# Softmax attention on one NeuronCore: the products with the values in two groups per pair of steps instead of four

## The chip, the core and the metric

The kernel runs on one core of a Trainium2 chip. The metric is the device time of one execution in microseconds. A core has a matrix engine (TensorE, PE in the rows; its weight loads are listed apart as PEld), VectorE (DVE), ScalarE (ACT), GpSimd (POOL) and SyncE (SP), which here issues DMAs. Each works through its own queue in order; they wait for each other by semaphores. PSUM, where matmuls put their results, has eight banks of 128 partitions x 512 fp32 values.

## What is computed

Four layers follow each other on x of shape (16, 512, 128): causal softmax attention, a mixture-of-experts feed-forward, a linear attention, and the feed-forward again. The change touches the first alone:

```python
def _L0_attn_a_ref(x, W, b):            # x is the layer-normed input, B, T, C = 16, 512, 128
    qkv = jnp.einsum('btc,oc->bto', x, W) + b
    q, k, v = jnp.split(qkv, 3, axis=-1)         # H = 16 heads of D = 8
    ...
    att = jnp.einsum('bhtd,bhsd->bhts', q, k) / math.sqrt(D)
    att = jnp.where(causal, att, -jnp.inf)
    att = jax.nn.softmax(att, axis=-1)
    y = jnp.einsum('bhts,bhsd->bhtd', att, v)
    return y.transpose(0, 2, 1, 3).reshape(B, T, C)
```

## The kernel before

**Tiling.** A batch has 16 heads; half a batch, 8 heads, is a unit (32 in all), two heads are a pair (128), four heads a quad (64). The 512 tokens of a head are cut into four blocks of 128. Scores are computed twice: once as rows, to find each row's maximum, and once as columns (keys on the partitions) with the maximum folded in, to be exponentiated. Causality leaves out the blocks above the diagonal.

**Steps.** Every engine runs the same loop over steps s from -19 to 131 (L345); `falls` (L348) says which unit of work an item does in a step. In step s TensorE makes the row scores of pair s + 7 and the column scores of pair s. Each in five tiles n = 0 to 4, alternating: the rows of tile n, then the columns of tile n.

- `rows_tile` (L659; matmuls at L654 and a masking matmul at L656) fills bank `ps_max[n % 3]`: 512 columns for n = 0 and 2, 384 + 128 for n = 1 and 3, twice 256 for n = 4. It waits at L667 until VectorE has reduced what the bank held: for tile 1 that is tile 4 of the step before, for tile 3 it is tile 0, for tile 4 it is tile 1. VectorE's reductions are `reduce_tile` (L564, L567 and L569, L558).
- `cols_tile` (L683, matmuls at L680) fills one of two banks `ps_exp` and waits at L690 for the exp two tiles back. ScalarE's exp (L487) writes `probs`.
- When all five exps of a pair are there, GpSimd puts zeros above the diagonal (L438, L441).
- `times_values` (L706, matmuls at L716) multiplies the probabilities of a quad by its values. Block j covers keys 128 j to 128 j + 127 and so 512 - 128 j query columns. Each of the quad's four heads uses 32 output columns of the array, so the four matmuls of a block stand in four column tiles side by side. Everything is fp32, which the trace shows as two records per matmul: eight records per block. All blocks add up in one bank, `ps_pv`. Block 0 waits for the mask (L710) and for the bank to be copied out (L714); block 2 (`LAST_TILE`) signals `pv_done`.
- Quad q is handled in steps 2q + 2 and 2q + 3. The table `VALUES_AT` (L703) says behind which tile of the even and of the odd step each block stands: block 0 behind tile 2 and block 3 behind tile 4 of the even step, block 1 behind tile 2 and block 2 behind tile 4 of the odd one.

**Work that comes at some steps** (s modulo 8): on TensorE the value projection (L738) at 4 behind tile 0, transposes of the normed input (L747) at 1 behind tile 1, transposes of the output (L757) at 3 and 7 behind tile 3 and ahead of the block that stands there, transposes of the maxima (L770) at the end of 1 and 5, and the query and key projections (L781) at the end of 1 and 2. On ScalarE: the copy of the products (`y_cols`, L518, waits for `pv_done`) and then the copy of the maxima (`max_rows`, L529) at the end of 1 and 5; the DMA of the maxima (L492) behind the first exp of 2 and 6; the copies of the projections (L499, L508, L511, L523) at 1, 2 and 3. On VectorE: the cutting of the maxima (L580 to L590) at 1 and 5, layer-norm statistics at 5, layer norm (L625) behind tiles 1 to 4 of 7, values (L639) at 4, and the normalisation (L541, L544) behind tile 4 of 3 and 7.

Of the kernel before, what the change touches and what calls it, by code (L numbers as in the profile page):

```python
# [45 lines left out]
def upto(i, per, const):  # L46


    value = i * per + const
    return max(value, 0) if isinstance(i, int) else value  # L50
# [216 lines left out]
def emit_softmax_attention(nc, g, a, src):  # L267
# [15 lines left out]
    with ExitStack() as ctx:  # L283
# [64 lines left out]
        def falls(i, s, every, offset, count):  # L348

            if (s - offset) % every:  # L350
                return None
            n = (s - offset) // every
            if isinstance(i, int) and not 0 <= i * (16 // every) + n < count:
                return None
            return n
# [4 lines left out]
        with nc.Block() as block:  # L360
# [290 lines left out]
            def _(pe):  # L651
# [7 lines left out]
                def rows_tile(i, p, n):  # L659

                    k, u = p % 4, p // 4
                    qs, ks = q_stack[u % 4], k_stack[u % 4]
                    if k == 0 and n == 0:
                        pe.wait_ge(stacked[u % 2], upto(i, 2 * 16 * STACK_DMAS, 16 * STACK_DMAS * (u // 2 + 1)))
                    bank = ps_max[n % 3]

                    pe.wait_ge(rows_reduced, upto(i, 2 * PP * 16, 2 * (PP * p + (-1, 0, -2, 1, 2)[n])))  # L667
                    if n == PP - 1:
                        rows(qs, ks, bank, 0, ORDER[2 * k], 1)
                        last = rows(qs, ks, bank, 256, ORDER[2 * k + 1], 1)  # L670
                    elif n % 2 == 0:
                        last = rows(qs, ks, bank, 0, ORDER[2 * k + n // 2], 3)
                    else:
                        rows(qs, ks, bank, 0, ORDER[2 * k + n // 2], 2)
                        last = rows(qs, ks, bank, 384, ORDER[2 * k + n // 2], 0)
                    last.then_inc(rows_scored, 1)
# [6 lines left out]
                def cols_tile(i, p, n):  # L683

                    k, u = p % 4, p // 4
                    qs, ks = q_stack[u % 4], k_stack[u % 4]
                    if k == 0 and n == 0:
                        pe.wait_ge(max_stacked[u % 2], upto(i, 32, 16 * (u // 2 + 1)))

                    pe.wait_ge(exp_done, upto(i, PP * 16, PP * p + n - 1))  # L690
                    bank = ps_exp[(p + n) % 2]
                    if n == PP - 1:
                        cols(qs, ks, bank, 0, ORDER[2 * k], 2)
                        last = cols(qs, ks, bank, 256, ORDER[2 * k + 1], 2)
                    elif n % 2 == 0:
                        last = cols(qs, ks, bank, 0, ORDER[2 * k + n // 2], 0)
                    else:
                        cols(qs, ks, bank, 0, ORDER[2 * k + n // 2], 1)
                        last = cols(qs, ks, bank, 384, ORDER[2 * k + n // 2], 3)
                    last.then_inc(cols_scored, 1)  # L700


                VALUES_AT = {(0, 2): 0, (0, 4): 3, (1, 2): 1, (1, 4): 2}  # L703
                LAST_TILE = 2

                def times_values(i, quad, j):  # L706

                    b, r, f = quad // 4, quad % 2, quad // 2 % 2
                    if j == 0:
                        pe.wait_ge(masked, upto(i, 32, 4 * quad + 4))  # L710
                        pe.wait_ge(v_aug_done, upto(i, 4, 2 * b + 2))
                        if r == 0:

                            pe.wait_ge(y_cols_done, upto(i, 4, quad // 2))  # L714
                    for c in range(4):
                        last = pe.matmul(ps_pv[32 * c:32 * c + 32, 128 * j:T],  # L716
                                         v_aug[b % 2][:, j, HL * f + 2 * c + r, :],
                                         probs[:, quad % 2, c, COLS[j]:COLS[j] + T - 128 * j],
                                         start=(r == 0 and j == 0), stop=(r == 1 and j == LAST_TILE),
                                         skip_group_check=True)  # L720
                    if j == LAST_TILE:
                        last.then_inc(pv_done, 1)

                def step(i, s):

                    later, now = falls(i, s, 1, -AHEAD, NP), falls(i, s, 1, 0, NP)
                    for n in range(PP):
                        if later is not None:
                            rows_tile(i, later, n)
                        if now is not None:  # L730
                            cols_tile(i, now, n)
                        b = falls(i, s, 8, -4, NB)
                        if n == 0 and b is not None:

                            k_read = upto(i, 8, 4 * b + 8)
                            pe.wait_ge(qk_full_done, min(k_read, 4 * NB) if isinstance(i, int) else k_read)
                            for j in range(TILES):
                                last = pe.matmul(ps_build[:, 128 * j:128 * j + 128], xn_t[:, b % 2, 128 * j:128 * j + 128],  # L738
                                                 g.weights_t[:, 4, :], start=True, stop=True)
                            last.then_inc(v_done, 1)  # L740
                        b = falls(i, s, 8, -15, NB)
                        if n == 1 and b is not None:
                            pe.wait_ge(xn_done, upto(i, 2, b + 1))

                            pe.wait_ge(v_aug_done, upto(i, 4, 2 * b - 2))
                            for j in range(TILES):
                                last = pe.transpose(ps_build[:, 128 * j:128 * j + 128], xn[:, j, :], g.ident[:, :])  # L747
                            last.then_inc(xn_turned, 1)
                        u = falls(i, s, 4, 7, NU)
                        if n == 3 and u is not None:  # L750
                            pe.wait_ge(y_cols_done, upto(i, 4, u + 1))

                            turned = upto(i, 4, u + 3)
                            pe.wait_ge(max_rows_done, min(turned, NU) if isinstance(i, int) else turned)
                            pe.wait_ge(y_norm_done, upto(i, 4, u))
                            for j in range(TILES):
                                last = pe.transpose(ps_turn[:, 128 * j:128 * j + 128], y_cols[:, 128 * j:128 * j + 128],  # L757
                                                    g.ident[:, :])
                            last.then_inc(y_turned, 1)
                        quad = falls(i, s - (s % 2), 2, 2, NP // 2)  # L760
                        if quad is not None and (s % 2, n) in VALUES_AT:
                            times_values(i, quad, VALUES_AT[s % 2, n])
                    u = falls(i, s, 4, -3, NU)
                    if u is not None:

                        pe.wait_ge(max_step, upto(i, 16, 4 * u + 4))

                        pe.wait_ge(y_norm_done, upto(i, 4, u - 2))
                        for j in range(TILES):
                            last = pe.transpose(turn_bf[0:PARTS * HL, 128 * j:128 * j + 128],  # L770
                                                max_parts[:, j].rearrange("p n h -> p (n h)"), g.ident_bf[:, :])
                        last.then_inc(max_turned, 1)
                    for n in range(2):
                        b = falls(i, s, 8, -15 + n, NB)
                        if b is not None:
                            if n == 0:
                                pe.wait_ge(xn_t_done, upto(i, 2, b + 1))
                            else:

                                pe.wait_ge(qk_full_done, upto(i, 8, 4 * b + 2))  # L780
                            pe.matmul(ps_build[:, :], g.weights_t[:, n, :], xn_t[:, b % 2, :], start=True, stop=True)\  # L781
                                .then_inc(qk_done, 1)

                run(pe, step)


# [828 lines left out]
```

## Time and profile before

| | |
|---|---|
| median of three runs | 1738.99 us (1738.43 to 1739.25) |
| the profiled execution | 1738.0 us, span in the trace 1735.8 us |
| TensorE busy | 1629.0 us, 94% of the span |
| VectorE busy | 1200.3 us, 69% |
| ScalarE busy | 926.7 us, 53% |
| GpSimd busy | 368.6 us, 21% |

The softmax attention lies between about 50 and 710 us of the span; from about 100 to 670 us both kinds of tiles run. Times in the rows are microseconds from the start of the span. A matmul's record begins when it starts to stream, and its end is modelled with the drain behind it: the next matmul starts before that end, so lengths of work on TensorE are read from start to start.

### The profile page before, as it was taken

What the parts mean: (1) busy time and instruction counts of PE and PEld (TensorE: products, weight loads), DVE (VectorE), ACT (ScalarE), POOL (GpSimd) and SP (SyncE); (2) the same over time, 40 slices, a digit from 0 to 9 for tenths busy, and PEclk for the clock granted to TensorE, in tenths of its full rate; (3) what the DMA queues carried; (4) which work ended last, traced back from release to release, by engine and by line L of the source; (5) the groups of instructions that cost most, each with busy time, mean ns of one, the idle gap of its engine ahead of it and who ended that gap; (6) DMA issues with size and microseconds to landing.
All of it is one profiled execution on the core that took longest, in us unless ns stands there. A gap on an engine that the chain in (4) does not pass through costs nothing. (4 is left out here: it accounts for less than half of the span.)

```text
span 1735.8 us, 41717 instructions
## 1 busy us (share of the span) xinstructions
PE 1629.0 (94%) x15789; PEld 1004.4 (58%) x15789; DVE 1200.3 (69%) x3119; ACT 926.7 (53%) x1458; POOL 368.6 (21%) x525
## 2 busy tenths in 40 slices
PE   1599999999999999699999799999999996999999
PEld 1355555555555554366666467777777775566665
DVE  5578777888888775477777455656565654777775
ACT  1167777777777777344443255555555552344443
POOL 5134444444444433200001000000000001000000
PEclk9789999999999999899999899999999998899999
DMA  3734444444444450000000000000000000000000
GB/s 59 141 71 65 64 66 61 61 64 64 67 59 66 64 64 6 1 1 0 0 0 0 1 2 2 2 2 2 2 2 3 2 2 2 1 25 0 24 24 25
DMA packets 59405, 50.74 MB, mean 29 GB/s; under 512 B 8019, under 2 KB 57702, under 8 KB 59238
## 3 DMA queue, kind: packets, MB, share of 16 engines
q1 hardware_dynamic: 57696, 47.36, 17.5%
q8 instruction: 113, 1.85, 0.5%
q10 hardware_dynamic: 1542, 1.08, 0.4%
q14 instruction: 54, 0.44, 0.1%
HBM read 5.68 MB, written 4.19 MB: 6 GB/s over the span
## 5 line engine op out<-in xcount | busy, mean ns | idle before, releaser
L487 ACT ACTIVATE probs<-ps_exp 128x512 f32<-128x512 f32 x640 | 367.1, 598 | 169.7 <-PE ps_exp L680 160.1
L654 PE MATMUL ps_max<-k_stack,q_stack 96*128 96x512 bf16 (+3 forms) x1024 | 275.6, 310 | 38.3 <-DMA k_stack<-parts 26.9
L1298 DVE TENSOR_TENSOR l_attn<-l_ps_attn,causal 128x1024 f32<-128x1024 f32 x128 | 156.8, 1225 | 167.5 <-PE l_ps_attn L1396 167.4
L680 PE MATMUL ps_exp<-q_stack,k_stack 99*128 99x512 bf16 (+3 forms) x1024 | 246.2, 302 | 4.6 <-ACT probs L487 3.3
L564 DVE TENSOR_REDUCE row_max<-ps_max 128x1 f32<-128x512 f32 x256 | 174.7, 682 | 68.3 <-PE ps_max L656 68.2
L931 ACT ACTIVATE f_silu<-f_ps_gate 128x512 f32<-128x512 f32 x160 | 95.6, 598 | 230.8 <-PE f_ps_gate L1078 230.4
L654 PEld LDWEIGHTS ps_max<-k_stack,q_stack 96*128 96x128 bf16 x1024 | 101.4, 99 | 202.2 <-DVE row_max L569 51.9
L1064 PEld LDWEIGHTS f_ps_out<-w_down,f_hidden 128*128 128x128 f32 x1280 | 165.7, 192 | 55.5 <-issue 39.0
L656 PE MATMUL ps_max<-mask_neg,ident_bf 128*128 128x128 bf16 x1024 | 197.1, 224 | 0.0
L716 PE MATMUL ps_pv<-probs,v_aug 128*32 128x512 f32 (+3 forms) x2048 | 190.3, 444 | 1.6 <-POOL probs L441 1.5
L567 DVE TENSOR_REDUCE row_max<-ps_max 128x1 f32<-128x384 f32 x256 | 141.0, 551 | 58.6 <-PE ps_max L656 56.3
L1064 PE MATMUL f_ps_out<-w_down,f_hidden 128*128 128x128 f32 x1280 | 172.2, 278 | 2.5 <-DVE x_all L1005 2.5
L438 POOL TENSOR_SCALAR_AFFINE_SELECT probs<-probs 128x768 f32<-128x768 f32 x128 | 110.5, 863 | 289.7 <-ACT probs L487 289.7
L1078 PE MATMUL f_ps_gate<-f_xn_t,w_gate 128*128 128x512 f32 x320 | 170.6, 616 | 0.0
L1081 PE MATMUL f_ps_up<-f_xn_t,w_up 128*128 128x512 f32 x320 | 165.9, 600 | 0.0
L1396 PEld LDWEIGHTS l_ps_attn<-l_query_feat,l_key_feat 64*128 64x128 f32 x2048 | 124.2, 187 | 50.2 <-DVE l_attn L1298 27.8
L1396 PE MATMUL l_ps_attn<-l_query_feat,l_key_feat 64*128 64x128 f32 x2048 | 148.7, 285 | 1.4 <-DVE l_attn L1298 1.4
L1028 DVE TENSOR_TENSOR f_gated<-f_ps_up,f_silu 128x512 f32<-128x512 f32 x128 | 88.5, 692 | 64.3 <-ACT f_silu L931 32.7
L680 PEld LDWEIGHTS ps_exp<-q_stack,k_stack 99*128 99x128 bf16 x1024 | 85.1, 98 | 56.8 <-ACT probs L487 34.1
L1037 DVE TENSOR_TENSOR f_hidden<-f_ps_coef,f_gated 128x512 f32<-128x512 f32 x128 | 88.3, 690 | 38.4 <-PE f_ps_coef L1100 28.2
L656 PEld LDWEIGHTS ps_max<-mask_neg,ident_bf 128*128 128x128 bf16 x1024 | 102.7, 100 | 18.3 <-issue 10.4
L1081 PEld LDWEIGHTS f_ps_up<-f_xn_t,w_up 128*128 128x128 f32 x320 | 62.1, 194 | 79.0 <-issue 65.4
(163 smaller groups left out, 2430.1 us busy)
## 6 DMA issues: line engine op xcount, KB each, us to landing
q_stack<-parts SPq DMA_DIRECT2D x288, 64.0 KB
k_stack<-parts SPq DMA_DIRECT2D x288, 64.0 KB
out_x<-x_all SPq DMA_DIRECT2D x3, 1024.0 KB, 5.1
x_all<-in_L_attn_a_x SPq DMA_DIRECT2D x1, 768.0 KB, 4.8
q_stack<-max_rows ACTq DMA_DIRECT2D x32, 24.0 KB
out_x<-x_all SPq DMA_DIRECT2D x1, 512.0 KB, 3.2
out_x<-x_all SPq DMA_DIRECT2D x2, 256.0 KB, 3.1
x_all<-in_L_attn_a_x ACTq DMA_DIRECT2D x1, 256.0 KB, 3.0
```

The source lines that it names most:

```text
L487: act.activation(dst, src, ACT.Exp, scale=SCALE).then_inc(exp_done, 1)
L564: dve.tensor_reduce(row_max[:, u % 2, 3, hl:hl + 1], bank[:, :], axis=AX.X, op=ALU.max)\
L567: dve.tensor_reduce(row_max[:, u % 2, 2, hl:hl + 1], bank[:, 0:384], axis=AX.X, op=ALU.max).then_inc(rows_reduced, 1)
L654: pe.matmul(bank[:, col:col + 128 * (j + 1)], qs[0:KROWS, hl, 128 * j:128 * j + 128], ks[0:KROWS, hl, 0:128 * (j + 1)], start=True, stop=F ...
L656: return pe.matmul(bank[:, col + 128 * j:col + 128 * (j + 1)], g.ident_bf[:, :], g.mask_neg[:, :], start=False, stop=True)
L680: return pe.matmul(bank[:, col:col + T - 128 * j], ks[0:MROWS, hl, 128 * j:128 * j + 128], qs[0:MROWS, hl, 128 * j:T], start=True, stop=True)
L716: last = pe.matmul(ps_pv[32 * c:32 * c + 32, 128 * j:T], v_aug[b % 2][:, j, HL * f + 2 * c + r, :], probs[:, quad % 2, c, COLS[j]:COLS[j] ...
L1064: last = pe.matmul(ps_out[:, 128 * j:128 * j + 128], hidden[:, n, 128 * j:128 * j + 128], g.w_down[:, n, :], start=(n == 0 and j == 0), st ...
L1078: pe.matmul(ps_gate[par][:, :], g.w_gate[:, n, :], xt, start=True, stop=True)\
L1081: pe.matmul(ps_up[par][:, :], g.w_up[:, n, :], xt, start=True, stop=True)\
L1298: dve.tensor_tensor(attn[:, u % 2, k].rearrange("p r j t -> p (r j) t"), ps_attn[:, :, :].rearrange("p r (j t) -> p (r j) t", j=TILES), g. ...
L1396: last = pe.matmul(ps_attn[:, r, 128 * j:128 * j + 128], key_feat[at, u % 2, k, 128 * j:128 * j + 128], query_feat[at, u % 2, k, 128 * j:1 ...
```

## The change

Blocks 0 and 3 of a quad now both stand behind tile 3 of the even step, and blocks 1 and 2 behind tile 3 of the odd step. The instructions themselves, their operands and their waits are the same.

```diff
-                VALUES_AT = {(0, 2): 0, (0, 4): 3, (1, 2): 1, (1, 4): 2}
+                VALUES_AT = {(0, 3): (0, 3), (1, 3): (1, 2)}
...
                         quad = falls(i, s - (s % 2), 2, 2, NP // 2)
-                        if quad is not None and (s % 2, n) in VALUES_AT:
-                            times_values(i, quad, VALUES_AT[s % 2, n])
+                        if quad is not None:
+                            for j in VALUES_AT.get((s % 2, n), ()):
+                                times_values(i, quad, j)
```

On TensorE, an even step before, from the columns of tile 2 to those of tile 3 (`ps_exp`), with the rows of tile 3 (`ps_max`) and block 0 (`ps_pv`):

```order
L680 MATMUL ps_exp<-q_stack,k_stack 128x512
L716 MATMUL ps_pv<-probs,v_aug 32x512 x4
L654 MATMUL ps_max<-k_stack,q_stack 128x384
L656 MATMUL ps_max<-mask_neg,ident_bf 128x128
L654 MATMUL ps_max<-k_stack,q_stack 128x128
L656 MATMUL ps_max<-mask_neg,ident_bf 128x128
L680 MATMUL ps_exp<-q_stack,k_stack 128x384
L680 MATMUL ps_exp<-q_stack,k_stack 128x128
```

The same place now:

```order
L680 MATMUL ps_exp<-q_stack,k_stack 128x512
L654 MATMUL ps_max<-k_stack,q_stack 128x384
L656 MATMUL ps_max<-mask_neg,ident_bf 128x128
L654 MATMUL ps_max<-k_stack,q_stack 128x128
L656 MATMUL ps_max<-mask_neg,ident_bf 128x128
L680 MATMUL ps_exp<-q_stack,k_stack 128x384
L680 MATMUL ps_exp<-q_stack,k_stack 128x128
L716 MATMUL ps_pv<-probs,v_aug 32x512 x4
L716 MATMUL ps_pv<-probs,v_aug 32x128 x4
```

Block 0 moved behind tile 3, and block 3 (128 columns) came up to it from behind tile 4.

On TensorE, the end of an odd step whose number is 5 modulo 8, before: the columns of tile 4, block 2, the transposes of the maxima (`ps_turn`), and the first tile of the next step:

```order
L680 MATMUL ps_exp<-q_stack,k_stack 128x256 x2
L716 MATMUL ps_pv<-probs,v_aug 32x256 x4
L770 MATMUL ps_turn<-ident_bf,max_parts 24x128 x4
L654 MATMUL ps_max<-k_stack,q_stack 128x512
L656 MATMUL ps_max<-mask_neg,ident_bf 128x128
L680 MATMUL ps_exp<-q_stack,k_stack 128x512
```

The same place now:

```order
L680 MATMUL ps_exp<-q_stack,k_stack 128x256 x2
L771 MATMUL ps_turn<-ident_bf,max_parts 24x128 x4
L654 MATMUL ps_max<-k_stack,q_stack 128x512
L656 MATMUL ps_max<-mask_neg,ident_bf 128x128
L680 MATMUL ps_exp<-q_stack,k_stack 128x512
```

Block 2 has left this place; the transposes follow the columns of tile 4, and nothing of `ps_pv` stands any more between the rows of tile 4 and the rows of the next step. From L761 on, line numbers of the changed kernel are one higher. The order on the other engines is the same.

## Rows read from the trace of the kernel before

**Rows 1.** Busy time in windows, and the mask's group between 150 and 640 us.

```profile
core 0: us, PE busy (x) PEld busy (x) DVE busy (x) ACT busy (x) POOL busy (x), PEclk, DMA share, GB/s
306.00:345.00 39.00, 39.00 (x356) 20.27 (x354) 31.46 (x83) 28.63 (x52) 17.11 (x25) 1.00 0.48 64
...
L438 POOL TENSOR_SCALAR_AFFINE_SELECT probs<-probs 128x768 f32<-128x768 f32 x101 | 87.2, 863 | 210.4 <-ACT probs L487 210.4
```

**Rows 2.** Timeline of TensorE, an even step: start, length, line, operation, count.

```profile
324.34 0.39 PE L654 MATMUL ps_max<-k_stack,q_stack 96*128 96x512 bf16 x1
...
324.62 0.38 PE L680 MATMUL ps_exp<-q_stack,k_stack 99*128 99x512 bf16 x1
324.84 0.33 PE L654 MATMUL ps_max<-k_stack,q_stack 96*128 96x384 bf16 x1
...
325.40 0.38 PE L654 MATMUL ps_max<-k_stack,q_stack 96*128 96x512 bf16 x1
...
325.75 0.39 PE L680 MATMUL ps_exp<-q_stack,k_stack 99*128 99x512 bf16 x1
326.07 1.07 PE L716 MATMUL ps_pv<-probs,v_aug 128*32 128x512 f32 x8
327.07 0.34 PE L654 MATMUL ps_max<-k_stack,q_stack 96*128 96x384 bf16 x1
...
327.42 0.38 PE L680 MATMUL ps_exp<-q_stack,k_stack 99*128 99x384 bf16 x2
327.64 0.27 PE L654 MATMUL ps_max<-k_stack,q_stack 96*128 96x256 bf16 x1
...
327.98 0.38 PE L680 MATMUL ps_exp<-q_stack,k_stack 99*128 99x256 bf16 x2
```

**Rows 3.** Timeline of TensorE, the last quad's four blocks.

```profile
703.96 2.36 PE L716 MATMUL ps_pv<-probs,v_aug 128*32 128x512 f32 x32 [1.50 <-POOL probs L441]
```

**Rows 4.** Timeline of TensorE around the transposes of the maxima, lead-in and step 5.

```profile
99.69 0.38 PE L680 MATMUL ps_exp<-q_stack,k_stack 99*128 99x256 bf16 x2
...
100.00 0.39 PE L770 MATMUL ps_turn<-ident_bf,max_parts 128*24 128x128 bf16 x4
...
353.24 0.64 PE L716 MATMUL ps_pv<-probs,v_aug 128*32 128x256 f32 x8
353.81 0.39 PE L770 MATMUL ps_turn<-ident_bf,max_parts 128*24 128x128 bf16 x4
354.14 0.39 PE L654 MATMUL ps_max<-k_stack,q_stack 96*128 96x512 bf16 x1
```

**Rows 5.** Timeline of VectorE: tile 3, then tiles 4 and 0 out of step 7.

```profile
327.62 0.56 DVE L567 TENSOR_REDUCE row_max<-ps_max 128x1 f32<-128x384 f32 x1 [0.37 <-PE ps_max L656]
...
362.53 0.69 DVE L558 TENSOR_REDUCE row_max<-ps_max 128x2 f32<-128x512 f32 x1
...
364.12 0.68 DVE L564 TENSOR_REDUCE row_max<-ps_max 128x1 f32<-128x512 f32 x1
```

**Rows 6.** Timeline of the lead-in, where a row tile waits for a reduction.

```profile
53.16 0.69 DVE L564 TENSOR_REDUCE row_max<-ps_max 128x1 f32<-128x512 f32 x1 [0.52 <-PE ps_max L656]
...
53.91 0.34 PE L654 MATMUL ps_max<-k_stack,q_stack 96*128 96x384 bf16 x1 [0.24 <-DVE row_max L564]
```

**Rows 7.** Timeline of ScalarE: exps of rows 2's step, then steps 5 and 6.

```profile
325.10 0.60 ACT L487 ACTIVATE probs<-ps_exp 128x512 f32<-128x512 f32 x1 [0.63 <-PE ps_exp L680]
...
327.84 0.60 ACT L487 ACTIVATE probs<-ps_exp 128x512 f32<-128x512 f32 x1 [1.06 <-PE ps_exp L680]
...
353.95 0.60 ACT L518 ACTIVATE y_cols<-ps_pv 128x512 f32<-128x512 f32 x1
354.44 0.57 ACT L529 ACTIVATE max_rows<-ps_turn 24x512 bf16<-24x512 bf16 x1
354.92 0.58 ACT L487 ACTIVATE probs<-ps_exp 128x512 f32<-128x512 f32 x1
...
355.82 1.08 ACT L487 ACTIVATE probs<-ps_exp 128x512 f32<-128x512 f32 x2 [0.32 <-issue]
```

## The prediction

> **What bounds the kernel now.** I read the stage that the change touches, softmax attention, first by busy time. A stretch of 39 us in its middle has TensorE busy for 39.00 us at a granted clock of 1.00, VectorE for 31.5 us and ScalarE for 28.6 us [rows 1]. TensorE has no idle time, the others have 20 to 27%. The mask on GpSimd runs once per step and counts 101 in the 490 us from 150 to 640 [rows 1]: a step takes 4.85 us, a pattern of eight steps 38.8 us. The order of TensorE's work then shows where its time goes in one step [rows 2]. I write R0 to R4 for the score tiles that VectorE reduces (L654, L656), C0 to C4 for those that ScalarE exponentiates (L680), V for a group of L716. The pitch is R to C 0.28 us for tiles 0 and 2, 0.34 for 1, 3 and 4, and C to the next R 0.22; R0 to R1 is 0.50, R1 to R2 0.56 [rows 2]. The one wait in these rows is C2, 0.35 behind R2 instead of 0.28. It is ScalarE's: the exp of C0 runs from 325.10 to 325.70 and C2 starts at 325.75 [rows 7, 2]. So TensorE sets the time, and ScalarE touches it by 0.07 us in some steps.
>
> **What a group costs, and what a merge saves.** C2 starts at 325.75, streams 512 columns (0.21 us, as C0 to R1 shows), and the V behind it starts at 326.07, 0.10 late. From there to R3 are 1.00 us [rows 2]. The block of 256 columns takes 0.57 from its start to the next instruction (353.24 to 353.81) [rows 4]; the 256 columns between the two are worth 0.43, so of the 1.00 some 0.85 is streaming and 0.15 is fixed. A group thus costs 0.25 us beyond its streaming. The end of the stage shows groups without other work between: all four blocks of the last quad, 32 records, take 2.36 us [rows 3], with the drain of the last pass in it. Their streaming is that of 1280 columns, 5 x 0.427 = 2.13 us; the block of 256 columns counts 0.64 from start to modelled end, but hands over after 0.57 [rows 4], so 0.07 of the 2.36 overlaps what would follow. 2.36 - 0.07 - 2.13 = 0.16 for four blocks, where one alone has 0.15. A boundary inside a group is nearly free and **each merge saves 0.24 us**. Sixteen groups in eight steps become eight: 8 x 0.24 = 1.92 us.
>
> Part goes back. The transposes of the maxima (L770), twice in eight steps, stood right behind a V and now stand behind C4. Between L680 and L770 the lead-in has 0.31 us for 0.21 of streaming, 0.10 of entry [rows 4]; leaving L770 costs 0.12 (353.81 to 354.14 for 0.21) and stays. In one of the two units the V ahead of it paid its full exit even so (0.57 us, rows 4), in the other it may have paid 0.10 less. Taken: 0.15 each, 0.30. TensorE's own work shrinks by **1.62 us in eight steps**, bounds 1.1 (boundary 0.06 dearer) and 1.7.
>
> The Trainium skill says otherwise of the boundary. Its page "TensorE: Matmul & The Clock Gate", section "The mechanism", has weight loads overlap running matmuls only where the row group differs, and all four column tiles here use all 128 rows. By that rule the next block's load would show at each boundary; the tail row speaks against it. It is a rival below.
>
> **What the two V groups covered.** R1 writes the bank that tile 4 of the step before used, so it waits for VectorE's reduction of that tile. R3 waits for tile 0 and R4 for tile 1 in the same way, and C(n) waits for the exp two tiles back. Before, a V stood between C4 and R0 and another between C2 and R3. Now the run C4, R0, C0, R1, C1, R2, C2, R3, C3 has no V in it, and one long V stands ahead of R4. Counting from R4 = 0: C4 at 0.34, R0 at 0.56, C0 at 0.84, R1 at 1.06, R2 at 1.62, R3 at 2.12.
>
> *VectorE.* A reduction starts 0.55 us behind its R when VectorE is free (327.07 to 327.62) [rows 2, 5], which after a V of 1.2 us it is. Tile 4's reduction takes 0.69 [rows 5], and in the lead-in, where TensorE does wait for VectorE, R3 starts 0.06 behind the end of such a reduction (53.85 to 53.91) [rows 6]. So R1 can start at 0.55 + 0.69 + 0.06 = 1.30 at the earliest instead of 1.06: **a wait of 0.24**. It shows where nothing else stands between C4 and R1. In steps numbered modulo 8, L781 (behind steps 1 and 2), L738 (in step 4) and L770 (behind 1 and 5) cover it; the runs out of steps 0, 4, 6 and 7 pay: 4 x 0.24 = 0.96. Whether 0.55 holds for tile 4 is not seen directly; before, its reductions were queued behind tile 3's. Bounds 0.50 and 0.65, that is 0.19 to 0.34 per run. In the run out of step 7 VectorE also does a normalisation and a slice of the layer norm between tiles 4 and 0: 1.59 us from one reduction's start to the next (362.53 to 364.12) [rows 5]. Tile 0 is then reduced at 0.55 + 1.59 + 0.68 = 2.82, R3 can start at 2.88, and R1's delay has brought it to 2.36: **0.52 more**. After step 3 the same normalisation has L738's work as cover. Sum 1.48.
>
> *ScalarE.* Out of step 5 its queue is exp of C4, copy of the products (L518), copy of the maxima (L529), exp of C0; they start 0.49, 0.49 and 0.48 us apart (353.95, 354.44, 354.92) [rows 7], with 0.49 taken from exp to copy as between the two copies. An exp starts 0.42 behind its C (327.42 to 327.84) [rows 2, 7]. So the exps fall at 0.76 for C4 and 2.22 for C0, which ends 2.82; C2 can start at 2.87. On TensorE L770 adds 0.10 + 0.22 + 0.10, so that C2 would stand at 1.90 + 0.42 = 2.32: **0.55**. The exp of C1 follows that of C0 by 0.90, since the DMA issue of the maxima stands between (354.92 to 355.82) [rows 7]: it starts at 3.12, ends 3.72, C3 can start at 3.77 and would stand at 2.87 + 0.22 + 0.34 = 3.43: **0.34**. Out of step 1 the same queue meets L781's microsecond, which covers C0; the DMA issue still puts exp C1 late, C3 waiting about 0.27 and C2 0.07. Some 0.01 at C3 in five other runs, 0.05. Sum 1.28. Before, three steps in eight had the 0.07 at C2: 0.22 comes off.
>
> GpSimd's mask of tile 4, which V waits for, ended well ahead and the first V of a quad moves one tile later, the run having the same length: nothing. The V's end moves from behind tile 4 to ahead of it, which frees L518 earlier; that is in the chain above.
>
> **The sum.** Eight steps: -1.62 + 1.48 + 1.28 - 0.22 = +0.92 us. About 14 such patterns run at full clock with both kinds of tiles: +12.9 us. Each wait was rounded up and the last pattern lacks the layer norm, so I take 12.5. The lead-in and the later stages don't change; in the tail, where no R tiles run, ScalarE sets the pace and two gaps become one, 0 +- 1.5 us. The profiled execution has 1738.0 us (span 1735.8), the median of the others 1738.99. 1738.0 + 12.5 = **1750.5 us**, 0.7% slower. With the bounds: VectorE's wait at 0.34 adds 5.6, at 0.19 takes off 2.8; the saving at 1.1 adds 7; half of ScalarE's term missing takes off 9. 1741 to 1758.
>
> **The rivals.** (A) *TensorE's saving stands whole*: the other engines have 20% and more idle, and before the change TensorE waits almost nowhere. Then 14.5 x -1.62 = -23.5, 1714.5 us. Against it: their idle time lies beside the Vs, and a tile's release is a latency, which an average share doesn't show. 7%. (B) *The other side*: the place is ScalarE's queue behind the odd steps. If L518 and L529 are done in the shade of the long V, the 1.28 falls away and eight steps come to -1.62 + 1.48 - 0.22 = -0.36: -5 us, 1733. The point from which it decides: all waits added, 1.62 + 0.22 = 1.84 us per eight steps; below it the new kernel is faster. For it: L518 no longer waits for a V behind C4. Against it: both stand behind the exp of C4, which comes only after that V. 8%. (C) *The weight loads show*. As a mechanism of this kernel, a load of 0.11 us stands open at each of the 8 boundaries, and the merge saves 0.13: +0.88 us in eight steps, 1763 us. This is what the Trainium skill's rule on row groups would bring. 3%. (D) The change not doing what it says: the order of TensorE's instructions has the two blocks adjacent in every step; nothing left for it but a surprise, 2%.
>
> **How the numbers follow.** My own case has 80%; 1741 to 1758 takes in its bounds, and what is left out is A, B and C. About 0.2%, 3.5 us, is what a measurement can tell from no change. Faster by more: A, B, together 14%. Within: between B and my case, 4%. Slower by more: 82%.
>
> **What would show it.** After the change L716's groups run as 16 records with one entry; R1 (L654, 384 columns) starts 0.06 behind a reduction's end (L558) in four steps of eight, and idle time of TensorE's loads ahead of L654 goes to VectorE; C2 and C3 out of step 5 stand right behind an exp. If R1 shows no wait, my VectorE term is wrong; if L529 ends before the exp of C0 is ready, ScalarE's is. VectorE's and ScalarE's busy time should not change.

## The result and the profile after

| | before | after |
|---|---|---|
| median | 1738.71 us (4 runs) | 1757.13 us (1755.96 to 1759.45, 4 runs) |
| ratio | 1 | 1.0111, 95% interval 1.0094 to 1.0129 |
| profiled execution | 1738.0 us, span 1735.8 | 1757.5 us, span 1755.3 |

The kernel is 1.1% slower. The forecast had the sign and two thirds of the size: 1750.5 us, 0.7%. Its mechanism held up to step 120 and failed in the steps behind it. Set against the median the forecast started from, the ratio gives 1758.3 us, just past the upper bound of 1758.

Busy time in the middle of the stage, in the same stretch as [rows 1]:

```profile
core 0: us, PE busy (x) PEld busy (x) DVE busy (x) ACT busy (x) POOL busy (x), PEclk, DMA share, GB/s
306.00:345.00 39.00, 37.52 (x350) 20.45 (x349) 31.32 (x82) 27.09 (x51) 16.22 (x24) 1.00 0.45 60
```

TensorE has idle time now (37.52 of 39.00), and it is still the engine with least of it. The clock is granted in full. The projection L738 comes once in eight steps; two of its groups, one pattern apart, in the trace after:

```profile
310.43 0.83 PE L738 MATMUL ps_build<-weights_t,xn_t 128*128 128x128 f32 x6
...
350.33 1.05 PE L738 MATMUL ps_build<-weights_t,xn_t 128*128 128x128 f32 x8
```

They are 39.90 us apart; the usual distance is 39.89 us after and 38.81 before. **A pattern of eight steps grew by 1.08 us**, where the prediction had 0.92.

**A merged group.** An even step and the start of the next, the counterpart of [rows 2]:

```profile
331.96 0.38 PE L680 MATMUL ps_exp<-q_stack,k_stack 99*128 99x384 bf16 x2
332.27 1.28 PE L716 MATMUL ps_pv<-probs,v_aug 128*32 128x512 f32 x16
333.49 0.28 PE L654 MATMUL ps_max<-k_stack,q_stack 96*128 96x256 bf16 x1
...
333.84 0.38 PE L680 MATMUL ps_exp<-q_stack,k_stack 99*128 99x256 bf16 x2
...
334.34 0.38 PE L680 MATMUL ps_exp<-q_stack,k_stack 99*128 99x512 bf16 x1
334.86 0.34 PE L654 MATMUL ps_max<-k_stack,q_stack 96*128 96x384 bf16 x1
```

Sixteen records now, and 1.22 us from their start to R4. 640 columns stream in 1.07, so the fixed part is 0.15, as for one block. The entry is 0.10 as before. The merge saves what was read. Then R1: C0 to R1 takes 0.52 where [rows 2] have 0.22.

**R1 waits for VectorE.** The same place on VectorE:

```profile
334.11 0.69 DVE L558 TENSOR_REDUCE row_max<-ps_max 128x2 f32<-128x512 f32 x1 [0.63 <-PE ps_max L656]
```

Tile 4's reduction starts 0.62 behind R4 (333.49) and ends at 334.80; R1 follows at 334.86, 0.06 later as in [rows 6]. R4 to R1 takes 1.37 instead of 1.06: a wait of 0.30. By the trace R0 to R1 is 0.80 instead of 0.50 in steps 0, 1, 5 and 7 of the pattern, four times, where the prediction put it.

**R3 of step 0.** VectorE out of step 7 (as in [rows 5]) and TensorE at R3:

```profile
369.19 0.69 DVE L558 TENSOR_REDUCE row_max<-ps_max 128x2 f32<-128x512 f32 x1 [0.69 <-PE ps_max L656]
...
370.44 0.42 DVE L544 TENSOR_TENSOR y_norm<-ps_turn,y_recip 128x256 f32<-128x256 f32 x1
370.78 0.68 DVE L564 TENSOR_REDUCE row_max<-ps_max 128x1 f32<-128x512 f32 x1
```

```profile
370.51 0.38 PE L654 MATMUL ps_max<-k_stack,q_stack 96*128 96x512 bf16 x1
...
371.52 0.34 PE L654 MATMUL ps_max<-k_stack,q_stack 96*128 96x384 bf16 x1 [0.35 <-DVE row_max L564]
```

R2 to R3 takes 1.01 instead of 0.50: 0.51 waited, against 0.52 forecast.

**Out of step 5.** ScalarE (as in [rows 7]) and TensorE:

```profile
359.27 0.60 ACT L487 ACTIVATE probs<-ps_exp 128x512 f32<-128x512 f32 x1 [1.28 <-PE ps_exp L680]
359.76 0.59 ACT L518 ACTIVATE y_cols<-ps_pv 128x512 f32<-128x512 f32 x1
360.24 0.57 ACT L529 ACTIVATE max_rows<-ps_turn 24x512 bf16<-24x512 bf16 x1
360.72 0.57 ACT L487 ACTIVATE probs<-ps_exp 128x512 f32<-128x512 f32 x1
```

```profile
358.85 0.38 PE L680 MATMUL ps_exp<-q_stack,k_stack 99*128 99x256 bf16 x2
359.45 0.39 PE L771 MATMUL ps_turn<-ident_bf,max_parts 128*24 128x128 bf16 x4 [0.21 <-DVE max_parts L590]
...
360.84 0.38 PE L654 MATMUL ps_max<-k_stack,q_stack 96*128 96x512 bf16 x1
...
361.35 0.39 PE L680 MATMUL ps_exp<-q_stack,k_stack 99*128 99x512 bf16 x1
361.57 0.33 PE L654 MATMUL ps_max<-k_stack,q_stack 96*128 96x384 bf16 x1
...
362.27 0.39 PE L680 MATMUL ps_exp<-q_stack,k_stack 99*128 99x384 bf16 x2 [0.20 <-ACT probs L487]
```

The four instructions on ScalarE start 0.48 to 0.49 us apart, exp C0 1.87 behind C4. C2 stands 0.51 behind R2 (0.23 too late) and C3 0.70 behind R3 (0.36 too late). L771 starts 0.60 behind C4 instead of 0.31: it waits for the last cut of the maxima (L590). In VectorE's queue three pieces of layer-norm statistics (L608), some 0.2 us each, stand ahead of it among the cuts; that they make it late is read from this order and was not tried. The three make 0.87 to 0.88 us, against 0.55 + 0.34 = 0.89 forecast: what TensorE loses at L771 it does not lose at C2 again.

Out of step 1, C2 and C3 waited 0.07 and 0.26 us, and five C2 or C3 about 0.01 each. All waits of a pattern: 4 x 0.30 + 0.51 + 0.87 + 0.33 + 0.06 = 2.97 us, against 2.76 forecast.

**The tail.** From step 121 on no row scores run. TensorE after, steps 124 and 125:

```profile
707.80 0.61 PE L680 MATMUL ps_exp<-q_stack,k_stack 99*128 99x256 bf16 x3
708.88 0.88 PE L680 MATMUL ps_exp<-q_stack,k_stack 99*128 99x384 bf16 x3 [0.47 <-ACT probs L487]
...
710.29 1.28 PE L716 MATMUL ps_pv<-probs,v_aug 128*32 128x384 f32 x16
711.51 0.61 PE L680 MATMUL ps_exp<-q_stack,k_stack 99*128 99x256 bf16 x3
```

C1, C2 and C3 all wait for an exp, each 0.5 to 0.9 us behind the tile ahead of it, and only then comes V: 3.7 us from C4 to C4. Before, step 125 had a V behind C2 and one behind C4:

```profile
691.43 0.88 PE L680 MATMUL ps_exp<-q_stack,k_stack 99*128 99x512 bf16 x3
...
694.72 0.85 PE L680 MATMUL ps_exp<-q_stack,k_stack 99*128 99x512 bf16 x3
```

From C0 to the next C0 that step takes 3.29 us, and step 124 ahead of it 3.65; after the change both take 3.70. ScalarE could do five exps in 2.5 us, but the exps of C3 and C4 now stand 1.53 us apart (710.40 and 711.93), since C4 comes only behind the long V. From C0 of step 120 to the end of the last exp it is 33.53 us against 30.08: **3.45 us**, where the prediction had 0 with 1.5 either way. Of these, 2.39 lie in steps 120 to 126. The other 1.06 lie in step 127, where the long V now stands ahead of C4 and so ahead of the last exp (3.92 us from C0 to C4 instead of 2.86).

**The account of the two profiled executions**: C0 of step 120 comes 14.8 us later, the tail adds 3.45, and behind the last copy of the products (L518) 1.3 us more go by. Sum 19.5. The 50 us behind that copy had a granted clock of 0.86 before and 0.80 after; but the kernel with rotated banks below also had 0.80 there and took 1028.9 us from the copy to the end, less than the 1029.4 of before. So the clock isn't shown to be the cause of the 1.3 us, and it stays open.

### The profile page after: what moved, and what is told of

It is laid out like the page before. It is cut to its first block and busy times, and to the rows that moved or that the text cites. A ratio compares the mean times of both kernels' runs of the same rounds, so it can differ in the third digit from the quotient of the medians.

```text
span 1755.3 us, 41717 instructions
## 1 busy us (share of the span) xinstructions
PE 1624.9 (93%) x15789; PEld 1015.2 (58%) x15789; DVE 1205.0 (69%) x3119; ACT 920.0 (52%) x1458; POOL 370.0 (21%) x525
## 3 DMA queue, kind: packets, MB, share of 16 engines
q10 hardware_dynamic: 1542, 1.08, 0.4%
## 5 line engine op out<-in xcount | busy, mean ns | idle before, releaser
L716 PE MATMUL ps_pv<-probs,v_aug 128*32 128x512 f32 (+3 forms) x2048 | 164.2, 438 | 2.1 <-POOL probs L441 2.1
L558 DVE TENSOR_REDUCE row_max<-ps_max 128x2 f32<-128x512 f32 x128 | 88.1, 688 | 97.7 <-PE ps_max L656 97.7
L680 PEld LDWEIGHTS ps_exp<-q_stack,k_stack 99*128 99x128 bf16 x1024 | 80.9, 98 | 68.0 <-ACT probs L487 36.8
```

The costliest lines, as they stand in the source:

```text
L680: return pe.matmul(bank[:, col:col + T - 128 * j], ks[0:MROWS, hl, 128 * j:128 * j + 128], qs[0:MROWS, hl, 128 * j:T], start=True, stop=True)
L716: last = pe.matmul(ps_pv[32 * c:32 * c + 32, 128 * j:T], v_aug[b % 2][:, j, HL * f + 2 * c + r, :], probs[:, quad % 2, c, COLS[j]:COLS[j] ...
```

## The experiments

The theories as the expectations name them. L: the loss is latency that the second V group had covered, at R1 and R3 for VectorE's reductions, at C2 and C3 for exps. M: a merged group itself costs. D: VectorE's rate, not one tile's latency, holds TensorE. Ratios are to the kernel before, run beside on the same chip, and the kernels are compared by them (0.1% is 1.7 us); "pattern" is the usual distance of L738's groups in the trace, 38.81 us before and 39.89 after the change.

**The price of a group.** The changed kernel, with the first half of R4 between the two blocks:

```diff
+                def first_half(i, p):
+                    u = p // 4
+                    pe.wait_ge(rows_reduced, upto(i, 2 * PP * 16, 2 * (PP * p + 2)))
+                    rows(q_stack[u % 4], k_stack[u % 4], ps_max[1], 0, ORDER[2 * (p % 4)], 1)
...
                     if n == PP - 1:
-                        rows(qs, ks, bank, 0, ORDER[2 * k], 1)
+                        if not 0 <= p - AHEAD - 2 < NP:
+                            rows(qs, ks, bank, 0, ORDER[2 * k], 1)
...
-                            for j in VALUES_AT.get((s % 2, n), ()):
+                            for m, j in enumerate(VALUES_AT.get((s % 2, n), ())):
+                                if m == 1 and later is not None:
+                                    first_half(i, later)
                                 times_values(i, quad, j)
```

> The changed kernel with each merged group cut in two by the first half of tile 4's row scores (one L654 of 256 columns and its L656), which follows anyway. The blocks stand where they are, VectorE and ScalarE get the same work, and the last instruction of R4 comes no later; the array only goes back to full width and out again once more per step. If a merge saves 0.24 us, as read from the trace, eight steps take 1.9 us more: some 27 us over the 125 steps that have it, 1784 us (1780 to 1788); the D waits at R1 count from the second half of R4 and could shrink by 0.16 us in four steps, which would leave 1775 to 1780. If a boundary inside a group costs as much as a switch, the time stays at 1757.

Measured 1786.3 us, ratio 1.0287 (1.0269 to 1.0304), 1.7% over the changed kernel's and inside the range given. Pattern 41.81 us: 1.92 us more for 8 groups more, 0.24 each; the waits at R1 and R3 are the same in its trace, and out of step 5 L771 waits 0.24 less and C2 0.24 more. An even step:

```profile
343.77 1.06 PE L723 MATMUL ps_pv<-probs,v_aug 128*32 128x512 f32 x8
344.76 0.28 PE L654 MATMUL ps_max<-k_stack,q_stack 96*128 96x256 bf16 x1
...
345.04 0.42 PE L723 MATMUL ps_pv<-probs,v_aug 128*32 128x128 f32 x8
345.39 0.28 PE L654 MATMUL ps_max<-k_stack,q_stack 96*128 96x256 bf16 x1
```

The first half has 384 columns, 0.16 us of streaming, and takes 0.28 from its start to the block's; that block hands over after 0.35, with 0.21 of streaming. So the gain from merging is real and of the size read in the prediction, which rules out that a boundary inside a group costs as much as a switch. A merged group is not what costs.

**Three waits, taken away one at a time.** Each is an edit to the changed kernel.

Row-score banks in rotation over all tiles, so that R1 waits for tile 3 and not for tile 4 (the line with the bank is changed for VectorE and for TensorE):

```diff
-                    bank = ps_max[n % 3]
+                    bank = ps_max[(PP * p + n) % 3]
...
-                    pe.wait_ge(rows_reduced, upto(i, 2 * PP * 16, 2 * (PP * p + (-1, 0, -2, 1, 2)[n])))
+                    pe.wait_ge(rows_reduced, upto(i, 2 * PP * 16, 2 * (PP * p + n - 2)))
```

> The changed kernel with the three row-score banks used in rotation over all tiles, (5 p + n) modulo 3, instead of n modulo 3: R1 then waits for tile 3 of the step before and not for tile 4, R2 for tile 4; nothing else moves. Theory L: the waits at R1 (0.30 us in the runs out of steps 0, 4, 6 and 7, 1.2 us in eight steps) go, a part comes back as waits at C2 or C3, the 0.5 us at R3 out of step 7 stays: 0.8 to 1.2 us off in eight steps, 1740 to 1746 us. Rival M: no change, 1757. Rival D (VectorE's rate, not one tile's latency, holds TensorE): no change, the waits move from R1 to R2 and R3, 1755 to 1758 us.

Measured 1747.2 us, ratio 1.0064 (1.0047 to 1.0080). Pattern 39.05, 0.84 us less. C0 and R1 out of step 7:

```profile
365.03 0.38 PE L680 MATMUL ps_exp<-q_stack,k_stack 99*128 99x512 bf16 x1
365.25 0.33 PE L654 MATMUL ps_max<-k_stack,q_stack 96*128 96x384 bf16 x1
```

C0 to R1 is 0.22 again. The pattern gained what L expected. The four waits at R1 were 1.20 us; a part came back, as L771 waits 0.28 longer and R3 of step 0 0.23 longer, both for VectorE. The kernel gained 0.47%, 8 us, less than 14 such patterns; the median is 1 us above the range given. In the trace the tail is 35.0 us long instead of 33.5. The granted clock there is 0.95 instead of 1.00: in step 122 a merged group of 16 records takes 2.36 us instead of 1.28, at the lower of the two levels (1.2 GHz). The waits for exps ahead of it, 1.03 and 0.53 us, are those of the changed kernel, which kept its clock. Theory D falls for the wait at R1: VectorE does the same work at the same rate.

The copy of the products ahead of tile 4's exp:

```diff
                     for n in range(PP):
+                        u = falls(i, s, 4, 5, NU)
+                        if n == PP - 1 and u is not None:
+                            act.wait_ge(pv_done, upto(i, 8, 2 * u + 2))
+                            act.wait_ge(y_turned, upto(i, 4, u))
+                            act.activation(y_cols[:, :], ps_pv[:, :], ACT.Copy).then_inc(y_cols_done, 1)
                         if p is not None:
...
-                    u = falls(i, s, 4, 5, NU)
-                    if u is not None:
-                        act.wait_ge(pv_done, upto(i, 8, 2 * u + 2))
-                        act.wait_ge(y_turned, upto(i, 4, u))
-                        act.activation(y_cols[:, :], ps_pv[:, :], ACT.Copy).then_inc(y_cols_done, 1)
```

> The changed kernel with ScalarE's copy of the products (L518) ahead of the exp of tile 4 instead of behind it, where it has only the end of the V to wait for. Theory L: the copy is done while TensorE streams R4 and C4, exp C0 comes up to 0.49 us earlier out of step 5, the waits at C2 and C3 there (0.23 and 0.36 us) shrink to about 0.1 and 0.2; the wait at L771 (0.28 us) stays. 0.3 to 0.5 us off in eight steps: 1750 to 1753 us. Rival M and rival D: no change, 1757 us.

Measured 1751.3 us, ratio 1.0085 (1.0069 to 1.0102). Pattern 39.61, 0.28 less. ScalarE out of step 5, behind the copy, then TensorE:

```profile
357.23 0.60 ACT L493 ACTIVATE probs<-ps_exp 128x512 f32<-128x512 f32 x1
357.83 0.59 ACT L529 ACTIVATE max_rows<-ps_turn 24x512 bf16<-24x512 bf16 x1
358.49 0.60 ACT L493 ACTIVATE probs<-ps_exp 128x512 f32<-128x512 f32 x1
```

```profile
358.79 0.38 PE L654 MATMUL ps_max<-k_stack,q_stack 96*128 96x512 bf16 x1
...
359.14 0.39 PE L680 MATMUL ps_exp<-q_stack,k_stack 99*128 99x512 bf16 x1
359.37 0.33 PE L654 MATMUL ps_max<-k_stack,q_stack 96*128 96x384 bf16 x1
...
359.94 0.34 PE L680 MATMUL ps_exp<-q_stack,k_stack 99*128 99x384 bf16 x1
```

Exp C0 comes 1.26 us behind exp C4 instead of 1.45 (360.72 after 359.27). With one instruction less between them it could be 0.97; now the copy of the maxima (0.60 behind the exp instead of 0.49) and exp C0 (0.66 behind the copy instead of 0.48) wait for TensorE, which waited at L771. C2's wait fell from 0.23 to 0.07 and C3's from 0.36 to 0.23. As L expected in kind, just under the 0.3 us given.

The normalisation behind tile 3 instead of tile 4:

```diff
-                        if u is not None and n == 4:
+                        if u is not None and n == 3:
                             normalise(i, u)
```

> The changed kernel with VectorE's normalisation of the output (L541, L544) behind tile 3's reduction instead of behind tile 4's: it is then done while TensorE streams the merged group. Theory L: the 0.51 us at R3 out of step 7 go or shrink to 0.1: 0.4 to 0.5 us off in eight steps, 1750 to 1752 us. Rival M and rival D: no change, 1757 us.

Measured 1751.1 us, ratio 1.0079 (1.0062 to 1.0096). Pattern 39.40, 0.49 less. VectorE out of step 7, then TensorE:

```profile
366.00 0.42 DVE L544 TENSOR_TENSOR y_norm<-ps_turn,y_recip 128x256 f32<-128x256 f32 x1
366.38 0.69 DVE L558 TENSOR_REDUCE row_max<-ps_max 128x2 f32<-128x512 f32 x1
```

```profile
367.70 0.38 PE L654 MATMUL ps_max<-k_stack,q_stack 96*128 96x512 bf16 x1
...
368.20 0.33 PE L654 MATMUL ps_max<-k_stack,q_stack 96*128 96x384 bf16 x1
```

R2 to R3 is 0.50: the wait is gone. VectorE did the normalisation while TensorE streamed the long V.

All three together:

> The changed kernel with all three: banks in rotation, the copy of the products ahead of tile 4's exp, the normalisation behind tile 3. Theory L: the three gains come from different waits and add up, 10 + 6 + 7 us off 1757: 1733 to 1737 us, at or just below the time before the change, since what is left (C2, C3 behind exps out of steps 1 and 5, the wait at L771, the tail) is about the saving of the merges. If they cover one another, 1740 to 1745 us. Rival M: stays over 1747 us.

Measured 1737.6 us, ratio 1.0002 (0.9991 to 1.0014). By the ratios the three took off 0.47%, 0.26% and 0.32%, together 1.05%; all at once take off 1.09%. Within the intervals, some 0.2% each, they add up. The median is 0.6 us above the range given. The shortest patterns have 38.46 us, below the 38.81 before. Others are up to 1 us longer, and the waits of this run name something new:

```profile
PE ps_exp L680 <- DMA q_stack<-max_rows: 3.4, 5, 0.9
```

C0 of some units waits for the maxima's DMA, 3.4 us in the 490 us from 150 to 640. With the changed kernel's own places, removing the waits brings the time back to that of before and no further.

**The tail.** The changed kernel, with the blocks apart again from step 122 on:

```diff
+                APART = {(0, 2): (0,), (0, 4): (3,), (1, 2): (1,), (1, 4): (2,)}
...
-                            for j in VALUES_AT.get((s % 2, n), ()):
+                            for j in (VALUES_AT if s < 122 else APART).get((s % 2, n), ()):
```

> The changed kernel with the blocks apart again, behind tiles 2 and 4, from step 122 on alone, where no row scores run any more. From the first exps of step 120 to the last exp the stage took 30.08 us before and 33.53 us after the change. Theory L (two gaps per step hide two of ScalarE's returns through its two banks, one gap hides one): the columns of tiles 1, 2 and 3 no longer all wait for an exp, 2.5 to 3.4 us less, 1754 to 1755 us. If the end of the stage is longer for another reason (the state in which the last full steps leave the queues), no change, 1757 us.

Measured 1753.4 us (5 runs), ratio 1.0088 (1.0075 to 1.0102), 0.23% or 4 us under the changed kernel; its pattern is 39.89. That is just under the range given. The copies of the products in its trace:

```profile
695.36 0.59 ACT L518 ACTIVATE y_cols<-ps_pv 128x512 f32<-128x512 f32 x1
...
721.70 0.60 ACT L518 ACTIVATE y_cols<-ps_pv 128x512 f32<-128x512 f32 x1 [3.87 <-PE ps_pv L717]
```

and in that of the changed kernel:

```profile
695.91 0.59 ACT L518 ACTIVATE y_cols<-ps_pv 128x512 f32<-128x512 f32 x1
...
724.63 0.60 ACT L518 ACTIVATE y_cols<-ps_pv 128x512 f32<-128x512 f32 x1 [3.87 <-PE ps_pv L716]
```

26.3 us from the first to the last instead of 28.7. From C0 of step 120 to the end of the last exp it is 31.15 us: 2.38 of the 3.45 us are back, just under the 2.5 expected. The 1.07 that stay lie in steps 120 to 122, 0.88 of them in 120 and 121, which still have the merged groups. The ratio shows more, 4 us, than the trace explains. So the place of the groups costs in the tail, as L says. Behind the stage, the profiled execution is 1.2 us shorter than that of the changed kernel (1029.5 against 1030.7 us from the last row above to the end of the span); before the change it was 1029.4.

**Other places for the merged groups.** Only `VALUES_AT` differs from the changed kernel's. Both behind tile 4:

```diff
-                VALUES_AT = {(0, 3): (0, 3), (1, 3): (1, 2)}
+                VALUES_AT = {(0, 4): (0, 3), (1, 4): (1, 2)}
```

> The changed kernel with its two merged groups behind tile 4 instead of tile 3; the number of groups is the same. Theory L (the loss is uncovered latency: TensorE waits at R1 for VectorE's reduction of tile 4 and at C2 and C3 for exps): a V of 1.2 us now stands between C4 and R0, so R1 never waits for tile 4; the run R0 to C4 has C2, C3 and C4 behind exps, some 0.1 to 0.2 us per step. The saving of 0.24 us per merge stays. Eight steps 0.3 to 0.5 us shorter than before the change: 1731 to 1736 us. Rival M (a merged group itself is what costs, by open weight loads or by disturbing its neighbours): as slow as the changed kernel, 1755 to 1760 us.

Measured 1740.9 us (10 runs), ratio 1.0027 (1.0015 to 1.0039). Pattern 39.16. M is refuted: as many merged groups, 0.84% less. But L's numbers were too good; the forecast of a gain failed. In step 2:

```profile
339.01 0.28 PE L654 MATMUL ps_max<-k_stack,q_stack 96*128 96x256 bf16 x1
...
339.85 0.39 PE L680 MATMUL ps_exp<-q_stack,k_stack 99*128 99x256 bf16 x2 [0.33 <-ACT probs L487]
```

C4 stands 0.84 behind R4, 0.50 too late, and C3 ahead of it was 0.26 late: the projections' copies stand among ScalarE's exps there, and no V stands between C2 and C4 any more to let them through. R3 of step 0 waits 0.33 and R4 0.09 for VectorE. The run without a V is as long as before the shift, and the waits are at its end.

Its tail takes 30.54 us, with as many groups as the changed kernel's 33.53. In steps 120 to 126 it loses 1.07 us against before, and in step 127, where the last exp no longer has a V ahead of C4, it wins 0.62. So one group per step instead of two costs little in the tail by itself; what cost 3.45 us is where it stands.

Both behind tile 2 (`{(0, 2): (0, 3), (1, 2): (1, 2)}`):

> The merged groups behind tile 2. Theory L: the run is R3, C3, R4, C4, R0, C0, R1, C1, R2, C2; R1 still waits for tile 4's reduction, by about 0.3 us where nothing covers it, and VectorE is further behind there since tile 3 was just before; C2 and C3 wait less, since V stands between them. Close to the time before, 1736 to 1743 us. Rival M: 1755 to 1760 us.

Measured 1751.4 us, ratio 1.0077 (1.0057 to 1.0097), 8 us over the expectation. Pattern 39.36. R1 of step 0 waited 0.30, R0 in steps 1 and 5 0.32 and in step 7 0.23, and out of step 5 L771 and C2 took 0.5 together. R0 waits for the reduction of tile 3, which the expectation had nowhere. And the tail was long (35.5 us, at a granted clock of 0.91), which I had not counted.

Both behind tile 2, with the banks in rotation:

> Both merged groups behind tile 2, banks in rotation. Theory L: at tile 2 without the rotation, R0 and R1 waited for VectorE in steps 0, 1, 5 and 7 (about 0.3 us at R1 of step 0, 0.12 us at R0 with 0.01 at R1 in the others by the trace) and C2 for an exp in step 6; with the rotation the waits at R1 go and R0 waits for tile 2, done long ago: 0.6 to 1.1 us less in eight steps, 1735 to 1742 us. Rival D: no change, 1751 us.

Measured 1738.4 us, ratio 1.0001 (0.9990 to 1.0012). Pattern 38.58: 0.78 less, as expected, and 0.23 below before the change; the tail (35.4 us against 30.1, at a granted clock of 0.90 against 1.00) takes it back.

Behind tile 2 of the even step and tile 4 of the odd one (`{(0, 2): (0, 3), (1, 4): (1, 2)}`):

> Blocks 0 and 3 behind tile 2 of the even step, blocks 1 and 2 behind tile 4 of the odd step: merged groups as in the changed kernel, but the busy ends of steps 1 and 5, with the copies and the transposes of the maxima, have a V again, while the run R3 to C4, R0 to C4 between the groups is longer (eight tiles) and the other shorter (two tiles of one step and none of the next: R0 to C2). Theory L: waits by latency of 1.0 to 1.4 us in eight steps against a saving of 1.7: 1732 to 1742 us. Rival M (merged groups cost by themselves): over 1750 us.

Measured 1737.6 us, ratio 1.0004 (0.9994 to 1.0013). Pattern 38.80. The waits eat the saving of the merges exactly. The expectation describes the run between the groups as longer than it is; in fact it is seven tiles after the even group and three after the odd one.

The same with the banks in rotation:

> The same places with the row-score banks in rotation. Theory L: the waits for tile 4's reduction at R1 in the runs out of even steps go too, 0.6 to 0.7 us less in eight steps: 1722 to 1732 us, faster than before the change. Rival D (VectorE's rate holds TensorE): no faster than the same places without the rotation.

Measured **1729.8 us, ratio 0.9962 (0.9949 to 0.9974)**: faster than before and after. Pattern 38.19, 0.62 below the one before the change. What TensorE still waits for in 490 us of it:

```profile
PE ps_turn L771 <- DVE max_parts L590: 6.5, 12, 0.5
PE ps_max L654 <- DVE row_max L569: 5.9, 14, 0.4
```

Control: the kernel before with the banks in rotation:

> The kernel before the change (blocks behind tiles 2 and 4, four groups per pair of steps) with the three row-score banks in rotation over all tiles. Theory L: before the change a V stands between C4 and R1 everywhere and R1 never waits for tile 4, so there is nothing to win: within 0.3% of the kernel before, 1733 to 1742 us. Rival B (the rotation is a gain of its own, whatever the groups): about 10 us faster, as it was on the changed kernel, 1726 to 1730 us.

Measured 1737.9 us, ratio 1.0005 (0.9995 to 1.0016), pattern 38.81. The rotation is worth nothing where R1 has a V ahead of it. B falls; together with the run above it is the merge that makes the rotation pay.

## Why the prediction was right and where it was not

Two steps failed. By mechanism: that ScalarE sets the pace in the tail and the change costs nothing there; it cost 3.45 us. By size: the wait at R1, taken as 0.24 us and measured as 0.30. They are worth 3.45 and 3.4 us, against a miss of 7.0 us between the profiled executions (19.5 for 12.5); the smaller differences nearly cancel.

- **TensorE's own work, -1.62 us per pattern**: right. From the pattern (39.89 = 38.81 - 0.22 + 2.97 - x) it is 1.67, and the split kernel has 0.24 per group by a run.
- **R1 waits for tile 4's reduction, in steps 0, 1, 5 and 7**: the place right, the size short. What failed is "a reduction starts 0.55 us behind its R", taken from tile 3. For tile 4 it is 0.62, inside the bounds given (0.50 to 0.65) and nearer the upper one. 0.30 instead of 0.24, four times: 0.24 us per pattern, some 3.4 us in the kernel. The rotation removed this wait and took 0.47% off. The prediction says that the start for tile 4 was not seen directly, as its reductions were queued. In step 51 and in 14 other steps of the trace before, nearly all with the number 3 modulo 8, VectorE was free for tile 4:

```profile
343.21 0.28 PE L654 MATMUL ps_max<-k_stack,q_stack 96*128 96x256 bf16 x1
...
343.82 0.69 DVE L558 TENSOR_REDUCE row_max<-ps_max 128x2 f32<-128x512 f32 x1 [0.32 <-PE ps_max L656]
```

That is 0.61 us, which would have given the 0.30.
- **R3 out of step 7, 0.52**: 0.51; moving the normalisation removed it.
- **ScalarE out of steps 5 and 1, 1.28 with the small ones**: 1.26, but 0.28 of it fell on L771, which waits for VectorE. The prediction had that wait nowhere; the chain on ScalarE behind it hid the mistake.
- **The tail, 0 within 1.5 us**: wrong. The step said that ScalarE sets the pace and two gaps become one. ScalarE's rate, 2.5 us for five exps, does not bind a step of 3.7 us. It is going back and forth through two banks that does: TensorE waits for exps ahead of the V, and ScalarE waits for C4 behind it. In the last step the V stands ahead of the last exp. It cost 3.45 us; putting the blocks apart from step 122 on gave 2.38 back.
- **The sum**: 14 patterns by 0.92 made 12.9, rounded down to 12.5. Measured up to step 120: 14.8. With the tail 18.2 us; the 1.3 us behind the stage in the profiled execution were not in the forecast, and their cause is open. The range was too narrow for its own terms: 1750.5 + 5.6 (VectorE's wait) + 7 (the saving) is 1763 already without the tail, where the prediction stopped at 1758.
- **Rivals**: A (the saving stands whole) and B (the copies fall in the shade of the V) are refuted, B by the very rows it named. C, open weight loads at the boundary, is refuted in the split kernel's trace and in the 1.22 us of a merged group. So the rule of the Trainium skill's page "TensorE: Matmul & The Clock Gate" (section "The mechanism"), that loads overlap matmuls only where the row group differs, does not describe these column tiles: the next block's loads were hidden with all four using the same rows.

## What to carry to other kernels

Work that looks like an interruption may be what covers a round trip to another engine. Before moving it, write down for each wait which instruction it is for, how long ago that one was issued, and what lies between. The gain of having fewer groups was real here, but came out only once the bank order no longer tied a tile to the one just two tiles before it. Work out the ends of a stage on their own: the mix of instructions is another one there, and so is what binds. And look for the length of a latency in the very case that will wait: it may stand in the trace already.

## What the runs showed of the hardware that I had not expected

- Leaving full width for four column tiles and coming back costs TensorE 0.24 us in bf16-fp32-bf16 order, measured by 8 more pairs per pattern for 1.92 us. Between the fp32 blocks themselves a boundary is free within 0.01 us: 1.22 us for the 640 columns of a merged group leaves the same 0.15 beyond the streaming as one block.
- VectorE's reduction of tile 4 starts 0.62 us behind the tile's first matmul, that of tile 3 0.55, though the last matmul of both is issued 0.29 us behind the first (333.78 after 333.49, and 327.36 after 327.07). Tile 0 has 0.55 too, with its last matmul at 0.22. Counted from the last matmul, the reductions that read 512 columns (tiles 0 and 4) start after 0.33 us and the one that reads 384 (tile 3) after 0.26, where VectorE was free, in both traces; some of tile 0 have 0.36. Why isn't shown.
- A DMA issue on ScalarE's queue delays the next instruction of the queue by some 0.4 us here: the two exps around the issue of the maxima start 0.90 us apart (360.72 and 361.62 on the changed kernel), where exps in a row start 0.49 apart.
